# An fp8 attention stage: where the output products are summed, and when ScalarE squares the early head tile

## What was changed

The output product of an even step is summed in bank 7 in place of bank 1. Before it writes there, it waits until ScalarE has read the values of the same step (`a_cb`), and the values product of the next step waits until VectorE has added the output to `X` (`v_out`). On ScalarE the square of a step's early head tile goes ahead of that step's exponentials.

```diff
-    MADE = {0: [("qx", 3, 8, 2), ("v", 0, 8, 0), ("o", 0, 16, 1)], 1: [("q", 0, 1, 0), ("k", 0, 1, 1)],
-            2: [("q", 1, 2, 2), ("v", 1, 10, 0), ("o", 1, 18, 1)], 3: [("q", 2, 3, 0), ("k", 1, 3, 1)],
-            4: [("q", 3, 4, 2), ("vx", 0, 12, 0), ("o", 2, 20, 1)], 5: [("qx", 0, 5, 0), ("kx", 0, 5, 1)],
-            6: [("qx", 1, 6, 2), ("vx", 1, 14, 0), ("o", 3, 22, 1)], 7: [("qx", 2, 7, 0), ("kx", 1, 7, 1)]}
+    MADE = {0: [("qx", 3, 8, 2), ("v", 0, 8, 0), ("o", 0, 16, 7)], 1: [("q", 0, 1, 0), ("k", 0, 1, 1)],
+            2: [("q", 1, 2, 2), ("v", 1, 10, 0), ("o", 1, 18, 7)], 3: [("q", 2, 3, 0), ("k", 1, 3, 1)],
+            4: [("q", 3, 4, 2), ("vx", 0, 12, 0), ("o", 2, 20, 7)], 5: [("qx", 0, 5, 0), ("kx", 0, 5, 1)],
+            6: [("qx", 1, 6, 2), ("vx", 1, 14, 0), ("o", 3, 22, 7)], 7: [("qx", 2, 7, 0), ("kx", 1, 7, 1)]}
...
-    def values(self, t, u):
+    def values(self, t, w, u):
...
+        outputs = [x for x in self.made[w - 1] if self.kind(x) == "O"]
+        if outputs:
+            t.wait_ge(self.v_out.sem, self.v_out.at(self.by_kind[outputs[-1]] + 1))
...
+    def read_by(self, w):
+        return min(w - self.PRE - 4, self.NU - 1) + 1
+
-    def output(self, t, item):
+    def output(self, t, w, item):
...
         self.released(t, item)
+        t.wait_ge(self.a_cb.sem, self.a_cb.at(self.read_by(w)))
...
         for w in self.steps():
             u = w - self.PRE
+            for x in self.early(w):
+                self.square(a, x)
             if self.on(u - 1):
                 self.exponentials(a, u - 1)
-            for x in self.early(w):
-                self.square(a, x)
             if self.on(u - 3):
                 self.copy_P(a, u - 3)
```

More of the change, by code:

```diff
@@ L3083, in __init__ @@
         self.made, self.index, self.by_kind, self.turn_of, self.bank_of, self.had = {}, {}, {}, {}, {}, {}
-        holder = [None] * 3
+        holder = [None] * 8
         for w in self.steps():
@@ L3188, in pe @@
             if self.on(u - 4):
-                self.values(t, u - 4)
+                self.values(t, w, u - 4)
             for x in self.heads(w - 2):
@@ L3193, in pe @@
                 if x[1] == "o":
-                    self.output(t, x)
+                    self.output(t, w, x)
                 else:
```

## The computation

```python
ln_out = _ln(hidden_states, ln_w, ln_b)
q  = _ln(_fp8_linear_pertensor(ln_out, wq, ...).reshape(b, s, g, hpg, d), qln_w, qln_b)    # 16 heads of 128
k  = _ln(_fp8_linear_pertensor(ln_out, wk, ...).reshape(b, s, g, d), kln_w, kln_b)         # 8 groups
v  = _fp8_linear_pertensor(ln_out, wv, ...).reshape(b, s, g, d)
core = _gqa(q, k, v).reshape(b, s, nh * d)
qx = _ln(_fp8_linear_pertensor(ln_out, wqx, ...), qxln_w, qxln_b)
kx, vx = jnp.split(jnp.einsum('bsi,oi->bso', cond, w_kv_x), 2, axis=-1)                    # kx gets an _ln too
xout = _gqa(qx, kx, vx).reshape(b, s, nh * d)
catq = _div_clamp_fp8(jnp.concatenate([core, xout], axis=-1), proj_smooth)
return jnp.einsum('bsi,oi->bso', catq, wproj) * (proj_in_scale * proj_w_scale)
```

## Where the time went without the edit

| | |
|---|---|
| time, median of 3 runs | 2251.4 us (2247.59 to 2263.85) |
| profiled execution | 2255.29 us, span 2253.4 us |
| busy in the whole span | PE 84%, PEld 52%, DVE 76%, ACT 61%, POOL 44% |
| busy in 1050 to 1100 us, in the stage's steady part | PE 46.12, DVE 45.17, ACT 42.02, POOL 31.16 us of 50 |
| granted TensorE clock there | 1.00 |
| score units in 1000 to 1192 us | 32 (128 exponentials of one head each), so 6.0 us a step |

### Profiler output for the unedited kernel

How to read it: one execution, slowest core, us unless ns; L and a number is a source line. 1 busy time by engine, 2 the same in 40 slices (tenths; PEclk the granted TensorE clock), 3 DMA queues, 4 the chain that set the end, 5 groups by cost and what they waited for, 6 DMA issues and landing times. The chain is left out here.

```text
span 2253.4 us, 41293 instructions
## 1 busy us (share of the span) xinstructions
PE 1902.3 (84%) x12949; PEld 1181.5 (52%) x12949; DVE 1715.7 (76%) x4093; ACT 1363.6 (61%) x3511; POOL 994.1 (44%) x1269
## 2 busy tenths in 40 slices
PE   5999889999779999999999998499387666888878
PEld 3444355666446666666666666366144234333335
DVE  4899849465578998998998988766587676788855
ACT  0677721244168888888888888133166766577753
POOL 3444200444276566666566543132675344333310
PEclk7899859999889999999999999599599888799999
DMA  6577520678230000000000000542698411577610
GB/s 149 143 178 177 141 92 1 188 243 264 86 64 20 18 18 22 20 20 23 18 18 20 15 3 1 200 147 77 174 257 237 124 28 27 130 191 193 156 50 38
DMA packets 258373, 223.66 MB, mean 99 GB/s; under 512 B 36607, under 2 KB 237970, under 8 KB 257906
## 3 DMA queue, kind: packets, MB, share of 16 engines
q1 hardware_dynamic: 234866, 179.26, 29.2%
q0 software_dynamic: 12240, 32.39, 5.5%
q10 hardware_dynamic: 11056, 9.38, 1.3%
HBM read 142.50 MB, written 79.32 MB: 98 GB/s over the span
## 5 line engine op out<-in xcount | busy, mean ns | idle before, releaser
L3586 POOL TENSOR_TENSOR f_hr<-f_hr,half_pow 128x4 f32<-128x4 f32 x192 | 214.2, 1116 | 155.1 <-DVE f_hr L3406 153.4
L966 ACT ACTIVATE a_PT<-bank 128x512 f32<-128x512 f32 x384 | 214.6, 604 | 80.1 <-PE bank L720 73.2
L852 DVE TENSOR_REDUCE a_nm<-bank 128x2 f32<-128x512 f32 x384 | 242.1, 682 | 24.5 <-PE bank L713 24.0
L3499 ACT ACTIVATE f_Pm<-bank,f_nmax 128x128 f32<-128x128 f32 x512 | 182.1, 378 | 94.5 <-DVE f_nmax L3421 94.3
L713 PE MATMUL bank<-a_stack_k,a_stack_q 57*128 57x256 bf16 (+1 forms) x768 | 163.1, 296 | 85.0 <-DVE a_nm L852 45.6
L3287 PE MATMUL bank<-f_cut_w,f_zc 128*128 128x512 f16 x768 | 200.4, 385 | 13.4 <-DVE f_raw L3416 7.2
L3580 POOL TENSOR_TENSOR f_Pm<-f_Pm,f_rs 128x512 f32<-128x512 f32 x128 | 138.1, 1079 | 148.2 <-DVE f_rs L3426 148.2
L3406 DVE TENSOR_REDUCE f_hr<-f_sq 128x4 f32<-128x516 f32 x192 | 132.1, 689 | 81.7 <-ACT f_sq L3534 80.4
L966 ACT ACTIVATE f_cut_w<-bank 128x512 f32<-128x512 f32 x256 | 141.7, 600 | 51.6 <-PE bank L720 40.9
L852 DVE TENSOR_REDUCE spare<-bank 128x2 f32<-128x512 f32 x256 | 162.2, 680 | 8.5 <-PE bank L713 7.0
L720 PE MATMUL bank<-a_stack_q,a_stack_k 60*128 60x256 bf16 (+1 forms) x768 | 154.5, 282 | 6.1 <-ACT a_PT L966 5.6
(11 more groups left out here) (418 smaller groups left out, 4918.5 us busy)
## 6 DMA issues: line engine op xcount, KB each, us to landing
o<-a_sums SPq DMA_DIRECT2D x32, 512.0 KB, 3.4
cut<-a_parts SPq DMA_DIRECT2D x64, 192.0 KB, 3.1
cut<-a_parts SPq DMA_DIRECT2D x96, 128.0 KB, 2.4
m_w<-in_w SPq DMA_DIRECT2D x32, 368.0 KB, 4.6
moe_out<-m_oe ACTq DMA_DIRECT2D x32, 256.0 KB
cut<-spare SPq DMA_DIRECT2D x32, 192.0 KB, 3.5
cut<-spare SPq DMA_DIRECT2D x48, 128.0 KB, 2.7
spare<-cut SPq DMA_DIRECT2D x32, 192.0 KB, 3.7
```

The costliest lines, as they stand in the source:

```text
L852: v.tensor_reduce(self.nm[:, g % 2, :, at % self.J, at // self.J], self.k.bank[h % 3][:, :].rearrange("p (n m) -> p n m", n=2), AX.X, ALU. ...
L966: a.activation(self.PT[:, h % 8, :, :].rearrange("p m n -> p (m n)"), self.k.bank[3 + h % 3][:, :], ACT.Exp).then_inc(self.a_exp.sem, 1)
L3499: x = a.activation(self.Pm[:, i, j * P:(j + 1) * P], ps[:, j * P:(j + 1) * P], ACT.Exp, bias=self.nmax[:, i, j:j + 1], accum_out=self.rs[: ...
L3586: g.tensor_tensor(f, f, self.k.half_pow[:, 0:self.HPB], ALU.pow).then_inc(self.g_hr.sem, 1)
```

## Measured

The edit cost 2.3% of the run time.

| | before | after |
|---|---|---|
| time, median of 4 runs | 2256.49 us (2247.59 to 2263.85) | 2308.09 us (2301.65 to 2312.73) |
| ratio, 95% interval | 1 | 1.0232 [1.0198, 1.0266] |
| profiled execution's span | 2253.4 us | 2310.7 us |
| first to last exponential of the stage (start to start) | 649.0 to 1394.6, 745.6 us | 650.0 to 1439.9, 789.9 us |
| first exponential to the last sum of an output product into `X` (start to start) | 649.0 to 1407.8, 758.8 us | 650.0 to 1458.1, 808.1 us |

The change is slower by 51.6 us in the medians. The two profiled spans differ by 57.3 us. Of these, 1.0 lies ahead of the stage's first exponential, 44.3 between the first and the last, and 5.0 between the last exponential and the last sum into `X`: that end of the stage takes 13.2 or 13.3 us in the kernels here that keep bank 1 and 16.9 to 18.4 in those with bank 7. So the stage lost 49.3 us.

What follows compares the result with a forecast made beforehand. No engine was full; a loop between PE and ScalarE was taken as the bound. Waits of some 1.7 us a pair for 0.94 make 0.8 us more, times 64 is 51 us: 2303 us, range 2245 to 2325.

Steps and rivals of the forecast that it cites:

- PE and ScalarE take turns: Steady part of the stage: the change closes a tighter loop between PE and ScalarE, 0.8 us more a pair, 51 us.
- wait at the second head turn: Odd step: PE there after 2.7 us, copy of the probabilities done after 3.5 us, so 0.8 to 1.0 us of wait.
- wait at the output product: Even step: smoothing ends at 4.7 us, PE arrives at 3.7; 1.0 us, perhaps 0.2 in half, 0.6 to 0.8 average.
- standstill a pair: PE's waits at output product and head turns: some 1.7 us a pair after the change, for 0.94 before.
- VectorE's wait for the squares: VectorE waiting for ScalarE's squares, 16.0 us in 192: most of it removed, but the saved idle time lies off the loop.
- strongest counter-case: Squares early enough that neither new wait shows: 44 us less, 2207 us; chance 0.16 of faster by over 1%.
- PE's old wait for the scaled key tile in bank 1: PE at the output product, behind VectorE's scaled key tile: 11.1 us in 192, which the change removes.

## Review

### Why the prediction was right, and which step was not

The main cause of the loss is ScalarE's order in the odd steps. Squaring the early head tile first puts a wait for PE's projection in front of the exponentials, and of everything behind them on ScalarE, although in a step read from the trace the maxima that they need had been ready for 2.26 us. PE, in turn, needs two results from behind the exponentials. One is ScalarE's copy of the turned (transposed) probabilities: in an odd step PE turns two head tiles, and the second goes into the bank that this copy empties. The other, since the output product moved to the bank of the values, is the smoothing of the even step, with which ScalarE reads the values out of that bank. So PE and ScalarE take turns, as the prediction said. With the odd steps' square put back behind the exponentials and all the rest of the change kept, the kernel took 2248.87 us in place of 2308.09, 0.4% less than before [0.9931, 0.9981]; the stage alone, from its first exponential to its last output sum, took 755.7 us in place of 808.1 (758.8 before).

The measured 2308 us lies 5 us from the forecast 2303. Point by point:

- Forecast: 0.8 to 1.0 us a pair of wait at the second head turn. Measured: 12.7 us in 15 pairs, 0.85 us.
- Forecast: 1.0 us of wait at the output product in pairs with a value projection, 0.2 us in those with the context's, 0.6 to 0.8 on average. Measured: 1.04 us and 0.19 us in the two kinds, 9.7 us in 15 pairs or 0.65 on average.
- Forecast: 1.7 us of standstill a pair in place of 0.94, so 0.8 us more (0.76 unrounded), 51 us in 64 pairs. Measured: the two waits make 1.50 us a pair. Over two whole sequences (eight pairs, 1006.81 to 1103.87 us before, 1051.22 to 1154.15 after) a pair grew from 12.13 to 12.87 us; PE's idle time gives 0.54 of it, from 0.97 to 1.51, and PE's busy time the other 0.20, from 11.16 to 11.36 for the same products. A group of products that is broken by a stop shows longer: eight head turns in one piece take 1.04 us, in two 0.60 and 0.63. The prediction had no term for that.
- The total is in part luck: the standstill was put 0.2 us a pair too high, which stands for the 0.20 of busy time that was left out, and of the 51.6 us by which the time grew, the stage shows 49.3 in the profiles, 44.3 of them from its first to its last exponential and 5.0 at its end, which the prediction did not look at.
- The step that missed: the change would remove most of VectorE's wait for the squares. That wait rose from 16.0 us in 16 pairs to 22.5 in 15. The square now starts as soon as PE's projection is done, but the projection itself comes too late: in an odd step read from the trace VectorE was free at 1105.41, the projection ended at 1105.48 and the square at 1106.11. The prediction counted nothing for this wait, so the sum did not suffer.
- The strongest counter-case (the squares come early enough that neither new wait shows, and 44 us are gained) did not come about: both waits showed.
- The two waits were added, each at its length. In sum that came out, but neither costs what it lasts. At 0.85 and 0.65 us a pair they would make 54 and 42 us in 64 pairs. With the copy moved ahead of the exponentials in the changed kernel the wait for it vanished, and the stage got 25.2 us shorter; with the output product put back into bank 1 it got 26.2 shorter; with both, 45.8. The kernel then took 0.9984 of the time before [0.9955, 1.0013], though ScalarE still stood 32.6 us in 192 in front of its squares, and 8.8 us of PE's old wait for the scaled key tile in bank 1 was back. What held the output product when only the copy was moved (1.35% of loss left [1.0074, 1.0195]) is ScalarE's own unbroken work from the odd square to the even smoothing, 8.74 us.
- The two changes do not cost the sum of what each costs alone: the order alone lost 1.5% [1.0092, 1.0208], the bank alone 0.3% [0.9995, 1.0057], both 2.3%; in the stage 23.1, 4.4 and 49.3 us. The wait in bank 7 is dear only behind the new order of the odd steps: 9.7 us in 192 in the changed kernel, it was 10.0 us with the odd steps' square put back, in the fastest kernel of all.

An instruction behind a waiting one waits too, as the 2.26 us of ready exponentials show. The Trainium skill says so in "PSUM — Partial Sum Buffer", section "Engine vs sequencer instructions": "ScalarE/VectorE/GpSimdE queues are strict FIFO". The trace agrees for ScalarE, by these 2.26 us.

The step was not set by the busiest engine's work alone: PE was busy 46.12 of 50 us before and 43.92 after, in a slower kernel. The Trainium skill warns in "Perfetto Trace Analysis", section "Identifying the Most-Contended Engine", that the busy share of matmuls is not a good measure of how close a kernel is to roofline, because pipelined instructions look smaller in the trace. The trace agrees in so far as the same products of a pair were 11.16 us of busy time in one kernel and 11.36 in the other, where they are broken by more stops.

Not tried: the odd steps' square ahead with the even steps' left behind, and the split of the 0.4% gain between the even steps' square and the bank. Why the output product's wait costs nothing visible once the odd steps' square is put back was not followed up.

### What to carry to other kernels

When an instruction is moved forward on an engine, ask what it waits for and which results of other engines stand behind it in the queue: a wait moves forward with it. Where two engines feed each other within one step, write the loop out with the durations of the rows and compare it with the present step; that gave the size here, in part by luck, and the busy shares did not. A wait that a trace shows is not yet its price: here waits that would make 54 and 42 us gave back 25.2 and 26.2 us when each was cut alone, and 45.8 when both were. So test by cutting each alone and both.

### What the runs showed of the hardware

A broken group of matmuls shows as more busy time and not only as idle time: eight transpositions of 128x128 took 1.04 us in one piece and 0.60 + 0.63 us with a stop between them, so about 0.2 us of the cost of this stop is counted as PE's work. In the unbroken run of the kernel before, the next product started 0.87 us behind the start of the eight (1096.22 and 1097.09), so 0.17 us of their record ran beside it; the profile's ends of matmuls are modelled. In the profile, a wait that ends by 0.1 us after another engine's last instruction can be listed as "issue": the output product at 1102.68 followed the smoothing that ended at 1102.58.
